# Expert blocks of two 64-row halves instead of one 128-row block, and another order of work around the batch 1 recurrence

**Profiler page.** One profiled execution on the slowest core, in us unless ns is written; L12 is line 12 of the kernel. 1 busy time (PEld: TensorE's weight loads), 2 busy tenths in 40 slices (PEclk: granted clock), 3 DMA queues, 4 the chain that ended last, 5 costly groups with the idle time before them and its releaser, 6 DMA issues.

```text
span 592.9 us, 9971 instructions
## 1 busy us (share of the span) xinstructions
PE 455.2 (77%) x3201; PEld 338.0 (57%) x3201; DVE 375.4 (63%) x936; ACT 267.6 (45%) x514; POOL 231.2 (39%) x309
## 2 busy tenths in 40 slices
PE   2756889999987598879955245868777999999934
PEld 1634545554544387767745223667466788888734
DVE  6594588787851648465497866965462566666526
ACT  7416666776784341417702370241523254444402
POOL 5960234433756306013102211156146266566610
PEclk9957599999997889898987566988699899999968
DMA  7491261111500299000000003988112455554262
GB/s 204 143 172 49 51 86 41 36 35 45 184 8 2 71 290 337 23 1 1 1 1 27 27 14 91 220 227 252 37 63 95 114 146 149 137 141 131 53 255 101
DMA packets 56083, 60.17 MB, mean 101 GB/s; under 512 B 10452, under 2 KB 46941, under 8 KB 56032
## 3 DMA queue, kind: packets, MB, share of 16 engines
q1 hardware_dynamic: 50864, 50.79, 32.3%
q0 software_dynamic: 5168, 8.74, 4.4%
HBM read 37.67 MB, written 25.75 MB: 107 GB/s over the span
## 4 chain that ended last, share of the span: by engine, by line
PE 43%; DVE 21%; issue 9%; ACT 8%; POOL 7%; DMA 7%; SPq 4%; POOLq 0%; DVEq 0%; ACTq 0%
PE ps L2133 6%; PE ps L1877 4%; PE ps L1856 4%; PE ps L1927 4%; PE ps L2152 3%; PE ps L1835 3%; PE ps L1915 3%; POOL y_slots_scratch L816 3%; PE ps L1916 3%; PE ps L1917 3%; POOL x_sorted_scratch L791 3%; DVE gain L1108 2%; PE ps L1889 2%; DVE st L908 2%; PE ps L2123 2%
## 5 line engine op out<-in xcount | busy, mean ns | idle before, releaser
L1548 ACT ACTIVATE probs<-ps 128x512 f32<-128x512 f32 x160 | 87.0, 598 | 40.8 <-PE ps L1856 40.2
L816 POOL DMA_INDIRECT y_slots_scratch<-yblk,ids x63 | 62.0, 984 | 47.5 <-issue 31.6
L1002 DVE TENSOR_REDUCE negm<-ps 128x2 f32<-128x1024 f32 (+1 forms) x64 | 67.8, 1082 | 16.8 <-PE ps L1845 16.3
L660 POOL TENSOR_TENSOR rstd<-ve,halfneg 128x4 f32<-128x4 f32 x15 | 15.3, 1023 | 121.5 <-DVE ve L937 57.0
L2133 PE MATMUL ps<-wgu,xcol 128*128 x252 | 58.3, 355 | 1.2 <-issue 0.7
L1835 PE MATMUL ps<-k_all,q_ring 64*128 64x512 f32 (+3 forms) x256 | 49.7, 397 | 8.6 <-DVE negm L1002 4.7
L1856 PE MATMUL ps<-q_ring,k_all 64*128 64x512 f32 (+3 forms) x256 | 42.2, 387 | 15.9 <-ACT probs L1548 13.0
L1877 PE MATMUL ps<-probs,v_all 128*32 128x128 f32 (+3 forms) x512 | 50.4, 469 | 5.0 <-DVE att L1030 3.5
L1856 PEld LDWEIGHTS ps<-q_ring,k_all 64*128 64x128 f32 x256 | 22.0, 196 | 49.5 <-ACT probs L1548 38.5
L1588 ACT CAST h_hi<-hf 128x512 fp32r<-128x512 f32 x28 | 17.4, 620 | 66.0 <-DVE hf L1060 66.0
L2133 PEld LDWEIGHTS ps<-wgu,xcol 128*128 128x128 f32 x252 | 40.3, 193 | 8.6 <-issue 5.2
(11 more groups left out here) (306 smaller groups left out, 1283.8 us busy)
## 6 DMA issues: line engine op xcount, KB each, us to landing
x_sorted_scratch<-pad SPq DMA_DIRECT2D x7, 1206.0 KB, 13.5
xblk<-x_sorted_scratch SPq DMA_DIRECT2D x63, 134.0 KB, 2.2
wgu<-in_moe_w SPq DMA_DIRECT2D x4, 1536.0 KB, 15.9
q_ring<-q_parts_scratch SPq DMA_DIRECT2D x64, 64.0 KB
ycomb<-y_slots_scratch SPq DMA_DIRECT2D x8, 512.0 KB, 7.3
wd<-in_moe_w SPq DMA_DIRECT2D x1, 3072.0 KB, 19.1
sraw<-in_moe_w SPq DMA_DIRECT2D x6, 384.0 KB, 3.2
q_parts_scratch<-qparts SPq DMA_DIRECT2D x4, 512.0 KB, 4.7
```

What stands on the lines that cost most here:

```text
L816: pool.indirect_dma_start(out=y_slots, out_offset=bass.IndirectOffsetOnAxis(ap=ids[:, i:i + 1], axis=0), in_=yblk[:, i % YR, :], in_offset ...
L1002: dve.tensor_reduce(negm[:, par, :, hp, qt], pair_of, AX.X, ALU.max, negate=True).then_inc(s1_read, 1)
L1548: act.activation(probs[:, par, u, :], ps[:, col_unit(g, u), :], ACT.Exp)\
```

**Starting point.**

- median of 3 runs: 596.93 us (595.95 to 599.43)
- profiled execution: 594.66 us, span 592.9 us, mean granted TensorE clock 0.878

**Task.**

```python
x = L0_attn_x                                                # (2, 512, 256)
x = x + _layernorm(_L0_attn_ref(_layernorm(x), ...))         # part 0: grouped attention, 32 heads, 8 kv heads
x = x + _layernorm(_L0_ffn_ref(_layernorm(x), W1, W2, W3))   # part 1: gated MLP, H = 1024
x = x + _layernorm(_L1_attn_ref(_layernorm(x), ...))         # part 2: recurrence over time
x = x + _layernorm(_L1_ffn_ref(_layernorm(x), ...))          # part 3: mixture of experts
...
# part 2
k = x * tmk + xs * (1.0 - tmk)        # xs is x shifted by one time step; v and r (with silu) alike
def step(carry, kv_t):
    a, b = carry
    k_t, v_t = kv_t
    t = jnp.maximum(u + k_t, w)
    e1 = jnp.exp(-w - t)
    e2 = jnp.exp(u + k_t - t)
    a = e1 * a + e2 * v_t
    b = e1 * b + e2
    return ((a, b), a / b)
return jnp.einsum('btd,ed->bte', wkv * r, Wo) + bo
...
# part 3: E = 32 experts, K = 4 of them for each row, F = 96, SF = 704
topw, topi = jax.lax.top_k(jax.nn.softmax(x @ gate_w), K)
topw = topw / jnp.sum(topw, axis=-1, keepdims=True)
def body(acc, ew):                    # over the experts
    h = jax.nn.silu(x @ wg_e) * (x @ wu_e)
    return (acc + c_e[:, None] * (h @ wd_e), None)
shared = jax.nn.silu(x @ sg) * (x @ su) @ sd
out = out + jax.nn.sigmoid(x @ seg) * shared
```

**Patch.** The sorted list is now cut into halves of 64 rows. Each of the 32 experts owns one half at a fixed place, for its first 64 rows, and the rest goes to 64 free halves whose experts the routing finds at run time. There are 48 blocks, each of two halves with two experts: in the first and the second block of every three, an own half and a free one, in the third two free halves. `block_up` and `block_down` make for each half a product of its own, with 64 columns of the array and 64 partitions of the same PSUM bank (the last block's two halves have one expert and one product). For the second of two free halves ScalarE copies that expert's weights to a fixed place (`copy_weights`), 15 times. A block is loaded by two transfers. TensorE runs a block's down product one turn later, VectorE its gate and hidden copy one turn later, and expert numbers are loaded four at a time. `x_sorted` is filled with padding by six transfers of 8 blocks instead of seven of 9.

In part 2, batch 1's mixes, keys and scan now stand ahead of batch 0's `route_top` and `route_places` on VectorE, and its scan alternates with batch 0's; `mix_low(1, q)`, the low parts of its mixes, moves from VectorE to GpSimd; the normed rows of part 2 to 3's batch 0 (`in_apply(2, 0)`) are written by ScalarE (`apply_rows`) after a small VectorE step (`in_shift`); `block_constants` stands in the MLP's units. `decay`, `gain`, `num`, `den` and `hb` have other places in SBUF, and the load of `wd` comes after batch 1's scan instead of after the MLP. TensorE's list follows: `mix_out(0)` after `keys(1)`, `mix_out(1)` after the first shared unit's up product.

```diff
-BLOCKS = N * TOPK // P + E - 1
+HB = P // 2
+LIMITS = N // HB - 1
+FREE = N * TOPK // HB
+BLOCKS = (E + FREE) // 2
+TRIOS = BLOCKS // 3
...
+        def own_expert(i):
+
+            return None if i % 3 == 2 else i // 3 * 2 + i % 3
+
+        def first_rows(i):
+
+
+            own = own_expert(i)
+            return E * HB + i * HB, (E + BLOCKS + i // 3) * HB if own is None else own * HB
...
+                for n, first in enumerate(first_rows(i)):
+                    sp.dma_start(xblk[half(n), i % XR, :], x_sorted[first:first + HB, :])\
+                        .then_inc(xb_in[i % XR], 16)
...
-            sp.wait_ge(z_done, 2)
-            sp.wait_ge(down_done, B * HC)
-            sp.dma_start(
-                wd[0:F, :, :],
-                moe_w.rearrange("v p f -> (v p) f")[0:E * F, 2 * D:3 * D]
-                .rearrange("(e f) d -> f e d", f=F)).then_inc(s_wd, 16)
-
             def load_up(k):
                 for w in range(2):
                     sp.dma_start(
@@ -604,6 +615,11 @@
                         .rearrange("v p f -> p v f")).then_inc(s_wgu, 16)
             sp.wait_ge(proj_r, DC * B)
             load_up(1)
+            sp.wait_ge(wkv_lo, DC * B)
+            sp.dma_start(
+                wd[0:F, :, :],
+                moe_w.rearrange("v p f -> (v p) f")[0:E * F, 2 * D:3 * D]
+                .rearrange("(e f) d -> f e d", f=F)).then_inc(s_wd, 16)
...
@@ gpsimd @@
             power(8)
+            power(9)
             chunk_low(0)
-            for n in range(9, 12):
-                power(n)
-            for c in range(1, SHARED):
+            mix_low(1, 0)
+            mix_low(1, 1)
+            chunk_low(1)
+            mix_low(1, 2)
+            power(10)
+            chunk_low(2)
+            power(11)
+            for c in range(3, SHARED):
...
@@ vector @@
             start_columns(1)
-            for u in range(B * HC - 2, B * HC):
-                mlp_unit(u)
-            out_stats(2, 0)
+            mlp_gate(B * HC - 2)
+            scan(0, 0, 0)
+            hidden_low(B * HC - 2)
+            mlp_gate(B * HC - 1)
+            scan(0, 1, 0)
+            hidden_low(B * HC - 1)
+            scan(0, 0, 1)
             out_stats(1, 1)
+            scan(0, 0, 2)
             out_apply(1, 1)
-            out_apply(2, 0)
-            in_stats(1, 1)
-            in_stats(2, 0)
+            scan(0, 0, 3)
             in_apply(1, 1)
-            in_apply(2, 0)
+            scan(0, 1, 1)
+            scan(0, 0, 4)
 
             def route_top(b):
 
@@ -1211,19 +1273,12 @@
                     wtop[:, h, 0:TOPK], wtop[:, h, 0:TOPK],
                     wsum[:, h, 0:1].to_broadcast((P, TPB, TOPK)), ALU.mult).then_inc(w_ready, 1)
 
-            def block_constants():
-
...
-            def mix_low(b, q):
-
-                for k in range(DC):
-                    dve.wait_ge(mix_hi, (3 * b + q) * DC + k + 1)
-                    dve.tensor_tensor(m_lo[:, q, k, :], mixed[:, (3 * b + q) % 2, k, :],
-                                      m_hi[:, q, k, :].bitcast(F32), ALU.subtract)\
-                        .then_inc(mix_lo, 1)
-
-            block_constants()
             mixes(1, 0)
-            mix_low(1, 0)
-            split_low(3, 0)
+            scan(0, 1, 2)
             mixes(1, 1)
-            mix_low(1, 1)
+            scan(0, 1, 3)
+            read_keys(1)
+            scan(0, 1, 4)
             mixes(1, 2)
-            mix_low(1, 2)
-            read_keys(1)
-            route_top(0)
+            out_stats(2, 0)
             scan(1, 0, 0)
             scan(1, 1, 0)
+            out_apply(2, 0)
+            scan(1, 0, 1)
+            in_shift(2, 0)
+            scan(1, 0, 2)
+            scan(1, 0, 3)
+            scan(1, 1, 1)
+            scan(1, 1, 2)
+            split_low(3, 0)
+            scan(1, 0, 4)
+            scan(1, 1, 3)
+            route_top(0)
+            scan(1, 1, 4)
+            shared_gate(0)
             route_places(0)
-            for step in range(1, 4):
-                scan(1, 0, step)
-            shared_unit(0)
-            for step in range(1, 4):
-                scan(1, 1, step)
-            scan(1, 0, 4)
-            scan(1, 1, 4)
+            shared_low(0)
+            out_stats(2, 1)
             shared_unit(1)
+            out_apply(2, 1)
+            shared_unit(2)
+            in_apply(2, 1)
+            shared_unit(3)
+            split_low(3, 1)
             route_weights(0)
-            shared_unit(2)
-            out_stats(2, 1)
-            shared_unit(3)
-            out_apply(2, 1)
             shared_unit(4)
-            in_apply(2, 1)
+            route_top(1)
             shared_unit(5)
-            split_low(3, 1)
-            route_top(1)
-            shared_unit(6)
             route_places(1)
+            shared_gate(6)
             block_experts()
+            shared_low(6)
             route_weights(1)
             for s in range(7, 2 * SHARED):
                 shared_unit(s)
@@ -1388,15 +1459,15 @@
                 dve.tensor_copy(hcol[0:F, i % 2, :], ps[0:F, 6 + i % 2, 0:P])\
                     .then_inc(bh_copied, 1)
...
-            for i in range(BLOCKS + 2):
+            for i in range(BLOCKS + 3):
                 if i < BLOCKS:
                     block_in(i)
-                if 0 <= i - 1 < BLOCKS:
-                    block_gate(i - 1)
+                if 0 <= i - 3 < BLOCKS:
+                    block_hidden(i - 3)
+                if 0 <= i - 2 < BLOCKS:
+                    block_gate(i - 2)
                 if i < BLOCKS:
                     block_ids(i)
-                if 0 <= i - 2 < BLOCKS:
-                    block_hidden(i - 2)
...
@@ scalar @@
+            def apply_rows(b):
+
+                act.wait_ge(nmr_ready, 1)
+                for t in range(b * TPB, (b + 1) * TPB):
+                    act.activation(rows[:, t, 0:D], xb[:, t, :], ACT.Identity,
+                                   bias=nmr[:, t:t + 1], scale=rstd[:, t:t + 1])\
+                        .then_inc(rows_ready, 1)
+            wkv_high(0, 0)
             columns(1)
             mixes(1, 0)
+            mixes(1, 1)
+            wkv_high(0, 1)
+            mixes(1, 2)
+            exponents(1)
+            chunk_high(2)
+            apply_rows(0)
+            chunk_high(3)
             split_high(3, 0)
-            mixes(1, 1)
+            wkv_high(1, 0)
             copy_logits(0)
-            mixes(1, 2)
-            chunk_high(2)
-            exponents(1)
+            shift(1, 1)
+            chunk_high(4)
+            wkv_high(1, 1)
             route(0)
-            chunk_high(3)
 
             def shared_unit(s):
 
@@ -1699,23 +1781,20 @@
                 high(u, u % 2)
...
+            def copy_weights(c, e):
+
+
+                act.copy(wcopy[:, c % 2, :, :, :], wgu[:, :, :, bass.ds(e * F, F)])
+                act.copy(wdcopy[0:F, c % 2, :],
+                         wd[0:F, bass.ds(e, 1), :].rearrange("p o d -> p (o d)"))\
+                    .then_inc(w_copied, 1)
+
+            act.wait_ge(etab_ready, 1)
+            act.wait_ge(s_wd, 16)
+            act.wait_ge(s_wgu, 64)
+            for i in range(BLOCKS + 4):
+                if i % 8 == 1 and 8 <= i <= 41:
                     diagonal(*diagonals[i // 8 - 1])
-                if i < BLOCKS:
-                    block_silu(i)
-                if i >= 2:
-                    block_out(i - 2)
+                if 0 <= i - 1 < BLOCKS:
+                    block_silu(i - 1)
+                if 0 <= i - 4 < BLOCKS:
+                    block_out(i - 4)
+                c = i // 3
+                if i % 3 == 0 and c < TRIOS - 1:
+                    copy_weights(c, act.value_load(etab[0:1, BLOCKS + c:BLOCKS + c + 1],
+                                                   min_val=0, max_val=E - 1))
             act.activation(first_root[:, :], ones[:, 0:TPB], ACT.Sqrt)
...
@@ tensor @@
             def block_up(i, e):
 
+                own, c = own_expert(i), i // 3
                 pe.wait_ge(bt_copied, i + 1)
-                if i >= 2:
-                    pe.wait_ge(b_mul, i - 1)
+                if own is None and c < TRIOS - 1:
+                    pe.wait_ge(w_copied, c + 1)
                 for k in range(DC):
-                    mm = pe.matmul(
-                        ps[:, 2 + i % 2, 0:2 * F].rearrange("p (w f) -> p w f", w=2),
-                        xcol[:, i % 2, k * P:(k + 1) * P], wgu[:, k, :, bass.ds(e * F, F)],
-                        start=k == 0, stop=k == DC - 1)
+                    cols = xcol[:, i % 2, k * P:(k + 1) * P]
+                    up = ps[:, 2 + i % 2, 0:2 * F].rearrange("p (w f) -> p w f", w=2)
+                    free = wgu[:, k, :, bass.ds(e * F, F)]
+                    if i == BLOCKS - 1:
+                        mm = pe.matmul(up, cols, free, start=k == 0, stop=k == DC - 1)
+                    else:
+                        second = (wcopy[:, c % 2, k, :, :] if own is None
```

(115 more changed lines are left out.)

127 lines of the change are left out of this document (70 added, 57 removed).

**Outcome.** Run time went down by 4.8%.

The changed kernel takes 566.47 us, the median of 4 runs (565.75 to 570.76), against 596.44 us for the kernel before (593.04 to 599.43): 0.9519 of it, 95% interval 0.9472 to 0.9566, some 30 us less. The profiled execution took 565.75 us with a span of 563.9 us and a mean granted clock of 0.871.

A forecast was written before the change was run, and what follows sets the result against it. TensorE was taken to bound the block stage, VectorE's recurrences and the waits around it the middle before it; 11 us from the blocks plus 14 from the middle made 25 us less, 572 us, range 552 to 591.

The forecast's parts named there:

- The blocks: Block stage: 48 blocks at about 1.8 us replace 63 at 1.54, 86 us against about 97, 11 us less.
- the middle: Stretch before the blocks, 300 to 380 us: 7 us from VectorE's moved work plus 7 from fewer TensorE gaps, 14 less.
- The addend of 0.2 to 0.3 us a block: Block stage: extra time per block for twice the products and the change of column group, giving about 1.8 us.
- The way to slower: Block stage: the two halves do not overlap, a block takes 2.6 us, 48 take 125, kernel 612 us; slower: chance 0.10.
- the first of the two terms: Middle, VectorE: losing batch 0's rows (2.92 us) and three low parts (1.31 each) saves some 7 us, mostly on the chain.
- The forecast's other 7 us: Middle, TensorE: output products and shared units come earlier with fewer gaps, 7 us off the 40 us it stood still.

The follow-up runs named there:

- the second piece alone: Changed kernel with batch 0's whole recurrence and its output products put back ahead of the MLP's last two units, all that follows keeping the new order: 579.02 us, ratio 0.971.

**Why the prediction was right, and where one of its terms was wrong.**

The forecast was 572 us, within 552 to 591 us, and faster; the kernel takes 566.47 us. The blocks were to give 11 us and gave 16.7; the middle was to give 14 and gave 15.5, but that these two are close is luck, as one half of the 14 was worth nothing and the other came from other places than forecast.

**The main cause.** Two changes of like size. 48 blocks in the place of 63 shorten the block stage from 102.5 to 85.8 us (16.7 us). The new order from the MLP's last units on shortens the stretch from the MLP's first down product to the first block from 242.4 to 226.9 us (15.5 us), as batch 1's recurrence begins sooner and no longer stands behind batch 0's routing, and VectorE is idle for 14.9 us less; 3.2 us are given back ahead of that stretch and behind the blocks. With the halves and the old order the kernel took 581.37 us, which splits the 30 us at the same place.

**The blocks: the mechanism was right, the size too small.** The forecast was that TensorE sets the pace, that the two 64-column products of a half's pair run side by side, and that a block takes 1.8 us where it took 1.54. They do run side by side: the two halves' products start 0.01 us apart, and a block takes 1.71 us. By the Trainium skill's page "TensorEngine Tiling (Array Packing)", section "Key Properties", tiles work independently but a change of the tiling mode drains the engine; the trace agrees with the first part, and for the second it has weight loads that stand idle for 0.39 and 0.18 us around a block's transposes:

```profile
480.92 0.20 PEld L2215 LDWEIGHTS ps<-ident,xblk 128*128 128x128 f32 x2 [0.39 <-issue]
...
481.40 0.13 PEld L2234 LDWEIGHTS ps<-wgu,xcol 128*64 128x64 f32 x1 [0.18 <-issue]
```

With whole 128-row products the idle time ahead of the transposes' weight loads falls from 19.3 to 6.4 us over the stage, and that ahead of the up product's from 10.8 to 0.7, which fits but isn't a measurement of a drain. With such products in the same 48 blocks (the second half's rows then get the first half's expert) the stage took 77.7 us, so the halves cost 8.1 us, and the smaller number of blocks together with the new order of the pipeline saves 24.8 (102.5 less 77.7); 15 blocks at their mean of 1.58 us are 23.6 of it. The forecast of 11 us (10.6 before rounding) was short of 16.7 for two reasons: 0.09 us a block over 48 blocks is 4.3 us, and 63 times 1.54 is 97 us where the stage with its fill, its drain and its uneven blocks took 102.5, while 48 times 1.71 is 82 where it took 85.8; that is 1.8 us more. The addend of 0.2 to 0.3 us a block itself was right only against another base: with whole products three blocks of four took 1.41 us, not 1.54, and 0.30 more with halves.

**The way to slower did not come.** Had the halves run one after the other, a block would have taken 2.6 us and the kernel, by the forecast's own parts, 611 us (it said 612). The right row to read for it was in the attention of the kernel before, where eight products on 32-column groups took 1.07 us for 512 elements and 0.43 for 128, which is four at a time.

**The middle: 14 us were forecast and 15.5 measured, but the first of the two terms was wrong.** Seven of them were to come from work taken off VectorE: the rows of batch 0, put at 2.92 us, and three low parts of 1.31. With that work back on VectorE in the new order the kernel took 566.85 us, the same as the changed kernel. Three things failed in that term. The row of 2.92 us was another one, the rows of batch 1 behind the MLP, which stay on VectorE; those moved took 1.38 us:

```profile
334.50 1.38 DVE L980 TENSOR_SCALAR rows<-xb,rstd,nmr 128x256 f32<-128x256 f32 x4
```

And of the low parts only one pair, 1.31 us, and 0.04 us of another stood on the chain of waits of the kernel before, where most of the 7 us were said to lie. The work left VectorE, but its result came no sooner: TensorE waits 5.6 us for the first low parts from GpSimd and 5.8 us from VectorE. And VectorE's busy time over the stretch hardly fell, 156.5 us before and 155.9 after (the sum of its windows from the MLP's first down product to the first block): the places of twice as many half-blocks cost more to find (two comparisons of 480 elements at 0.65 us where 256 took 0.42, and the reductions alike), and some instructions wait for GpSimd, as the last section shows.

**The rest of the middle comes from the order, and only as a whole.** The forecast's other 7 us, fewer gaps, were in truth all 15, and they didn't come from where it took them. It took them from the 40 us in which TensorE stood still between 300 and 380 us; in the changed kernel TensorE stands still for 41.1 of the 79.2 us that answer to them. The gaps went ahead of that stretch and behind it: TensorE's idle time up to the MLP's last product fell from 10.7 of 50 us to 3.1 of 40, and from the second shared unit's down product to the first block from 14.9 of 70.4 us to 10.2 of 57.4. In the latter TensorE also had the higher granted clock, 0.97 against 0.87 before; how much of these 13 us the clock makes, no run separates. VectorE did nearly the same work with 14.9 us less idle time; from 310 to 350 us it is busy for 36.04 of 40.

Two pieces make it, and each needs the other. All four combinations with halves, with three lengths from the traces, in us: from the MLP's first to its last down product, from there to the second shared unit's down product, and from there to the first block:

| MLP's last units | behind them | kernel | MLP | then | then |
|---|---|---|---|---|---|
| after batch 0's recurrence | old order | 581.37 | 102.3 | 71.4 | 70.7 |
| after batch 0's recurrence | batch 1's mixes and recurrence ahead of batch 0's routing | 579.02 | 102.7 | 79.0 | 58.8 |
| alternating with it | old order | 586.81 | 88.8 | 88.8 | 70.8 |
| alternating with it | batch 1's mixes and recurrence ahead of batch 0's routing | 566.47 | 89.9 | 79.6 | 57.4 |

(586.81 was measured on another chip, where the kernel before took 597.61 us against 595.70.) So the alternation shortens the MLP's stretch under either order, but under the old order all of it and 4 us more are lost in the next stretch. The new order behind makes the last stretch 12 to 13 us shorter under either, and holds the middle one at 79 us, where the old order had 71.4 without the alternation and 88.8 with it. The alternation brings the MLP's end forward by 13 us (322.6 to 309.6 us), which lets batch 1 start sooner; but VectorE profits only if its list then lets batch 1's mixes in among batch 0's remaining steps. With the alternation alone, batch 1's first mix started at 344.9 us, 36 us after the MLP's last product; with both it started at 325.4, and the last reciprocal of batch 1's recurrence at 363.6 us against 382.8 in the old order. Everything behind follows: batch 1's places in the sorted list are known at 417.0 us instead of 435.0, the scatters and the blocks' row loads follow, and the first block starts at 446.6 instead of 461.6. With that, what the first block waits for has changed. In the kernel before it waited for its rows:

```profile
460.38 0.87 PE L2123 MATMUL ps<-ident,xblk 128*128 128x128 f32 x3 [4.29 <-DMA xblk<-x_sorted_scratch]
```

In the changed kernel the row loads are issued from 441.05 us on, and TensorE is still at the shared expert's last products:

```profile
444.40 0.28 PE L2021 MATMUL ps<-schunks,h_hi 128*128 128x256 f32 x1
446.60 0.41 PE L2215 MATMUL ps<-ident,xblk 128*128 128x128 f32 x2 [1.92 <-issue]
```

So by this trace the blocks of the changed kernel start when the shared expert ends, and sooner places alone would gain little more. With the second piece alone the recurrence also ended sooner (376.0 us), but TensorE then finished the shared expert's units only at 458 us and the blocks started at 460.4: what VectorE gained, the later start of the shared units took back. This account of the interaction is read from the traces; that the two pieces need one another is measured, and why is not tested by a run of its own.

**What to carry to other kernels.**

Where two batches go through one engine's in-order list, an order is worth what it lets the second batch start, and two moves that gain little or nothing one by one (2.4 us, and none) can gain 15 together: test orders as pairs, and judge them by how busy the limiting engine is in its window. When work is taken off an engine, first see in the trace that the row is the one that moves, then ask whether the result arrives sooner at whoever waits for it; its busy time alone says nothing. Blocks padded for every expert can be halved by giving each half of the array's columns its own weights: the pair costs a little (8.1 us over 48 blocks here), if the engine overlaps the two, and the kernel's own products on column groups show beforehand whether it does.

**What the runs showed of the hardware that was not expected.**

A small VectorE instruction can take as long as a GpSimd instruction that runs beside it. On the changed kernel's timeline, VectorE's cast of 32 elements, at 0.18 us in the kernel before, took 1.84 us and ended within 0.03 us of GpSimd's subtraction:

```profile
371.42 1.83 POOL L804 TENSOR_TENSOR schunks<-sraw,schunks 128x768 fp32r<-128x768 f32 x1 [12.05 <-ACT schunks L1712]
```

```profile
371.44 1.84 DVE L1251 CAST topf<-topi 128x32 f32<-128x32 uint32 x1
373.32 0.69 DVE L1255 TENSOR_TENSOR eq<-iota,topf 128x512 f32<-128x512 f32 x1
```

The same holds for 32 elements of `ex`, 1.73 us beside a GpSimd instruction that ended with it, and for the 2.92 us of rows that the forecast took for work: one of its four instructions took 1.93 us beside a GpSimd instruction of 1.80, where four of them undisturbed take 1.38. The Trainium skill's page "SBUF — State Buffer", section "SBUF: two separate sides", says that VectorE and GpSimd share a port pair as an exclusive lock, held for the whole instruction by whichever starts first, where the VectorE instruction has two inputs in SBUF or runs in a mode that uses both ports; these rows agree, as the cast started 0.02 us after GpSimd's instruction. Not every instruction is held: a reciprocal took its usual 1.75 us from 326.70 us on, while GpSimd's low part ran from 326.90 for 1.27. GpSimd's low part of 512 elements took 1.29 us (median of twelve) where VectorE's takes 0.69, so work moved there is both slower and able to hold VectorE up.
